# The gate products of a Mamba block on VectorE instead of GpSimd, one state later in its order

### Which function is being tuned?

```python
xz = xn @ w_in
x_in, z = jnp.split(xz, 2, axis=-1)          # 384 channels each
u = silu(conv(x_in) + conv_b)
...
y_ssm = jnp.einsum('bln,bldn->bld', C_ssm, R * S) + u * D_param
return x + y_ssm * jax.nn.silu(z) @ w_out    # y_ssm * silu(z) is the gate product
```

### What was edited?

VectorE makes the three gate products. The first stands behind `states(1)`, the second behind `states(2)`, the third behind `outputs(2)`. GpSimd's loop over the gates is gone; the copy of the values, which stood behind its first gate, now follows its last product for `du_ready`.

```diff
-             (66, "e15c"), (66, "e15d"), (67, "main0a"), (67, "main0b"), (68, "main1a"), (69, "main1b"),
-             (69, "main2a"), (69, "main2b"), (70, "flag"), (72, "mix0"), (72, "mix1"), (72, "ln2")]
+             (66, "e15c"), (66, "e15d"), (67, "main0a"), (67, "main0b"), (68, "main1a"), (68, "gate0"), (69, "main1b"),
+             (69, "main2a"), (69, "gate1"), (69, "main2b"), (69, "gate2"), (70, "flag"), (72, "mix0"), (72, "mix1"),
+             (72, "ln2")]
...
                 du(2)
-                for m in range(ND):
-                    g.wait_ge(pv.free(f"xz{ND + m}"), pv.freed(f"xz{ND + m}"))
+                if i is not None:
+                    g.wait_ge(ao_ready, at(i, "ao_ready", 3))
                     g.sem_inc(waits_apart, 1)
-                    g.wait_ge(main_ready, at(n, "main_ready", m + 1))
-                    g.tensor_tensor(gated[:, m, 0:T2], gated[:, m, 0:T2], zs[:, m, :], ALU.mult).then_inc(gate_ready, 1)
-                    if m == 0 and i is not None:
-                        g.wait_ge(ao_ready, at(i, "ao_ready", 3))
-                        g.sem_inc(waits_apart, 1)
-                        copy_values(1)
+                    copy_values(1)
...
+                def gate(m):
+
+                    taken(f"xz{ND + m}")
+                    v.sem_inc(waits_apart, 1)
+                    v.wait_ge(main_ready, at(n, "main_ready", m + 1))
+                    v.tensor_tensor(gated[:, m, 0:T2], gated[:, m, 0:T2], zs[:, m, :], ALU.mult).then_inc(gate_ready, 1)
+
                 for m in range(ND):
                     yield f"main{m}a"
                     states(m)
+                    if m > 0:
+                        yield f"gate{m - 1}"
+                        gate(m - 1)
                     yield f"main{m}b"
                     outputs(m, y15)
+                yield f"gate{ND - 1}"
+                gate(ND - 1)
```

### What did one profiled run look like?

The page is one execution under the profiler, slowest core; times in us unless marked ns, Lnnn a source line. Parts: engine busy times, 40 slices in busy tenths (PEclk is TensorE's granted clock), DMA queues, the critical chain, the costliest instruction groups (busy, mean ns, idle before and its releaser), DMA issues.

```text
span 8247.4 us, 136637 instructions
## 1 busy us (share of the span) xinstructions
PE 7184.2 (87%) x45893; PEld 4177.5 (51%) x45893; DVE 5918.4 (72%) x10839; ACT 4073.6 (49%) x5175; POOL 1224.3 (15%) x989
## 2 busy tenths in 40 slices
PE   4688888899888889988888988888998888899887
PEld 3345555455555445555454555544555554455554
DVE  3667777776777776777777677777767777776776
ACT  1244455554445555445555544555544555554454
POOL 1101111111111110111111011111111111101111
PEclk8789899999999999999999999999999999999998
DMA  2111122122112212211212211221221122122112
GB/s 55 31 35 38 34 44 49 32 49 49 32 38 46 45 35 49 45 35 39 46 35 46 49 38 34 44 49 32 49 49 33 37 46 49 32 49 49 31 39 45
DMA packets 378835, 342.33 MB, mean 42 GB/s; under 512 B 124834, under 2 KB 368486, under 8 KB 377956
## 3 DMA queue, kind: packets, MB, share of 16 engines
q1 hardware_dynamic: 377956, 331.13, 18.3%
HBM read 215.26 MB, written 135.91 MB: 43 GB/s over the span
## 4 chain that ended last, share of the span: by engine, by line
PE 57%; DVE 24%; issue 9%; ACT 6%; POOL 1%; DVEq 1%; PEldq 0%; DMA 0%; ACTq 0%; SPq 0%; POOLq 0%
PE PS L2138 12%; PE PS L1820 7%; PE PS L1847 7%; PE PS L2043 7%; PE PS L1824 4%; PE PS L1810 4%; DVE decays L1386 3%; ACT big L1295 3%; DVE smax L1738 3%; PE PS L1952 2%; PE PS L2141 2%; PE PS L1865 2%; PE PS L1983 2%; DVE gated L1394 2%; DVE gated L1393 2%
## 5 line engine op out<-in xcount | busy, mean ns | idle before, releaser
L1738 DVE TENSOR_REDUCE smax<-PS 128x1 f32<-128x732 f32 (+1 forms) x2338 | 2114.8, 915 | 1202.1 <-PE PS L2141 778.0
L1295 ACT ACTIVATE big<-PS 128x732 f32<-128x732 f32 (+1 forms) x2304 | 1783.0, 777 | 2392.6 <-PE PS L2141 1562.9
L2138 PE MATMUL PS<-big 96*128 96x366 bf16 (+3 forms) x9284 | 2246.8, 337 | 384.9 <-DVE smax L1738 102.7
L2138 PEld LDWEIGHTS PS<-big 96*128 96x128 bf16 (+3 forms) x9284 | 817.3, 105 | 1690.7 <-issue 565.1
L2141 PE MATMUL PS<-negbig,identb 128*128 128x128 bf16 (+4 forms) x5416 | 1169.5, 217 | 0.0
L2043 PE MATMUL PS<-big,V 128*17 128x366 f32 (+1 forms) x9248 | 985.3, 502 | 45.9 <-issue 25.9
L999 POOL TENSOR_SCALAR V<-Vn 128x384 f32<-128x384 f32 x98 | 152.2, 1553 | 4104.7 <-ACT Vn L1187 3682.5
L2141 PEld LDWEIGHTS PS<-negbig,identb 128*128 128x128 bf16 (+1 forms) x5416 | 568.3, 105 | 169.3 <-issue 45.8
L1820 PE MATMUL PS<-xTE,w_in 128*128 128x366 f32 x816 | 353.9, 562 | 102.3 <-DVE smax L1738 87.2
L1295 ACT ACT_TABLE_LOAD x224 | 287.4, 1283 | 131.9 <-issue 109.6
L1952 PE MATMUL PS<-w_out,gated 128*128 128x192 f32 x1224 | 241.0, 363 | 94.0 <-PEq L1942 60.5
(11 more groups left out here) (286 smaller groups left out, 11437.5 us busy)
## 6 DMA issues: line engine op xcount, KB each, us to landing
big<-scr_qk SPq DMA_DIRECT2D x1188, 91.5 KB, 3.9
scr_qk<-decays SPq DMA_DIRECT2D x132, 411.8 KB, 3.3
scr_tok<-hX SPq DMA_DIRECT2D x34, 567.0 KB
scr_emb<-scr_tok SPq DMA_DIRECT2D x35, 546.8 KB
scr_h<-hY SPq DMA_DIRECT2D x33, 576.0 KB, 3.0
hX<-scr_h SPq DMA_DIRECT2D x32, 576.0 KB, 8.3
hX<-scr_base SPq DMA_DIRECT2D x32, 567.0 KB
inner<-scr_emb SPq DMA_DIRECT2D x34, 480.0 KB
```

What stands on the lines that cost most here:

```text
L1295: a.activation(halves(PT[0:w, GH * (n % 2) + hh, :]), pv.wide(job, w), ACT.Exp).then_inc(pv.free(job), 1)
L1738: v.tensor_reduce(smax[0:w, hd, j:j + 1], pv.wide(job, w), AX.XY, ALU.max).then_inc(pv.free(job), 1)
L2138: ins = t.matmul(pv.slot(job)[0:w, c, 0:CW], lhsT=left[0:n_rows, 128 * j:128 * j + w], rhs=right[0:n_rows, c0:c0 + CW], start=True, stop=l ...
```

### How fast was the old version?

| what | value |
|---|---|
| time, median of 3 runs (lowest to highest) | 8249.43 us (8246.75 to 8253.58) |
| the profiled execution's own time; its span | 8249.99 us; 8247.4 us |
| busy: TensorE, VectorE, ScalarE, GpSimd | 87%, 72%, 49%, 15% |
| chain that ended last: TensorE, VectorE, GpSimd | 57%, 24%, 1% |
| the gate product on GpSimd (L1032), 102 times | 244.9 us, mean 2401 ns |
| the scan of a state on VectorE (L1386), 102 times | 272.4 us, mean 2670 ns |
| copy of the values (L999) between the first two gates, in the turn read below | from 4051.96 us, 1.87 us |
| two starts of the same copy, one turn apart | 4015.90 and 4257.48 us |

### Faster or slower?

The edit hardly moved the run time (-0.23%).

| what | before | after |
|---|---|---|
| time, median of 14 runs each (lowest to highest) | 8248.16 us (8238.10 to 8256.53) | 8228.38 us (8220.51 to 8237.32) |
| ratio after to before, 95% interval | | 0.9977 (0.9969 to 0.9985) |
| profiled execution: time; span | 8249.99 us; 8247.4 us | 8237.32 us; 8235.6 us |

A forecast was written before the change was run, and what follows sets the result against it. VectorE was taken to set the pace at each turn's end; 3.0 - 2.84 + about 0.3 gave roughly 0.4 us more a turn, about 13 us over 32 turns, less a microsecond or so: 8260 us (8240 to 8279 us).

The forecast's parts named there:

- VectorE sets the pace at the end of the turn: End of each turn: VectorE's arrival at the addition counts; TensorE stands still 3.17 us until VectorE frees a PSUM slot.
- Three gate products added, 3.0 us: End of each turn, on VectorE's path: three products of the 0.91 us size, with waits some 3.0 us more.
- Two scans falling from 3.10 to 1.68 us: VectorE's state scans: two beside GpSimd's gates fall back without them, removing 2 x 1.42 = 2.84 us a turn.
- The copy of the values, 0 to 0.5 us: GpSimd's moved copy, at VectorE's first output: holds VectorE up 0 to 0.5 us; before, it cost nothing.
- The sum, 0.4 us more in a turn: Whole turn of 241.6 us: 3.0 - 2.84 + about 0.3, roughly 0.4 us more; about 13 us over 32 turns.
- A microsecond or so less in the first image: First image, where TensorE did wait for the gates: a microsecond or so saved, once.
- The way to the other side, 8230 us: End of turn: copy free, waits hidden, outputs faster; 0.6 us less a turn. Faster by over 0.2% had chance 0.15.

### Why was the prediction wrong?

The prediction was 8260 us (8240 to 8279 us), slightly slower; measured were 8228.38 us, 0.23% faster.

**The main cause.** The gain does not come from the work that moved. The gate products of the first two images, which stand ahead of the loop, lengthen VectorE's program there by 11 instructions, and so every operation in the loop stands 11 places later. In the kernel before, VectorE stopped in each turn between the third convolution's first product and the next row maximum, for 0.47 us where 0.12 us is normal. VectorE was 0.35 us later from there on, and at the full clock TensorE's score products at the end of that stretch came 0.28 us later (8.26 against 7.98 us behind the convolution's product). After the change the same place of the program lies just behind the start of an earlier row maximum of 0.92 us, and no gap is seen there. With twelve semaphore increments ahead of the loop of the kernel before, and nothing moved, the kernel took 8230.67 us; with the gates on VectorE in the loop only, and the program ahead of it as long as before, it took 8245.47 us (before: 8248.16 us). With the whole change and so many increments more that the loop begins 255 instructions later than before, it took 8249.06 us, and with one more, 256 later, 8269.32 us; about 20 us of both are the increments themselves, taken once. In the four kernels with the gap a turn took 242.22 to 242.33 us, in the three without it 241.72 to 241.80 us: 0.5 us, or 16 us in 32 turns, of the 19.8 us measured between the medians. In the two profiled executions, whose spans are 11.8 us apart, 31 turns gave 15.8 us and what follows the last first state 2.45 us, while the first images took 6.45 us more.

**What is shown and what is not.** Shown is that the gap hangs on the place of the operations in VectorE's program, that it comes back after 256 instructions, and that one instruction decides on it. The traces also tie the place to the fetching of instructions. In each of the 32 turns of each of the four traces with the gap, a packet on the second instruction queue (q14) starts 0.65 to 0.97 us behind the start of the delayed row maximum. In the trace with the loop 255 instructions later it starts 1.06 to 1.35 us behind it, and with 11 or 12 there is none there, but one some 3.3 us ahead. In one turn before, it starts at 4216.61 us, and the row maximum at 4215.94 us; the view of the queues from 4216.5 to 4216.8 us:

```profile
q14 instruction: 1, 0.01, 7.1%
```

How this costs 0.35 us is open: the row maximum does not wait for that packet, which starts after it. That the step is 256 is not shown either, as loops that begin 0, 11, 12, 255 and 256 instructions later do not tell a step of 256 from one of 128. The packets point to 128. The pages of the kernel before, and of it with 256 instructions more, have on that queue:

```profile
q14 instruction: 390, 3.19, 0.1%
```

```profile
q14 instruction: 392, 3.21, 0.1%
```

That is two packets of 8.2 KB for 256 instructions, while the 489 packets of 16.4 KB on the first instruction queue stayed 489. And between this gap and a smaller one, 256 instructions earlier in the program, one more packet of that queue moves with the program, at a place without a gap: in the same turn it starts 4.15 us behind the start of a row maximum at the first convolution, as with 256 instructions more, and 0.43 us behind it with 11 more. The Trainium skill (Runtime: NRT & Kernel Launch, section Instruction fetch mechanics) states that instructions are refilled in blocks of 16 KiB, 256 instructions, and that crossing into the next is mostly hidden. The return of the gap after 256 agrees with that, but the packets here are half as large, and 0.35 us of one crossing were not hidden.

At the full clock the gap costs 0.28 us of a turn (8.44 against 8.16 us from the convolution's product to the copy of the self scores). The other 0.2 us show up in the traces as different turns in which TensorE is at 1.2 and not at 2.4 GHz; by the granted clock it was at the lower level for 1458 us of the profiled execution before and 1429 us after. No run separates this part, and the kernels with and without the gap do not differ in it in one direction throughout (1476 us with the loop 255 instructions later, no gap). The first images of the profiled execution after, those ahead of the loop, ended 6.45 us later than before (the loop's first Mamba block begins at 655.21 and not at 648.76 us), and this goes with TensorE's clock, too. From the first Mamba block's first state to the second's it is 199.6 to 199.7 us in the three traces with the gates of the first two images on VectorE, and 193.0 to 193.3 us in the four with these gates on GpSimd. Behind the first block, between 270 and 280 us, the granted clock was 0.50 in those three traces and 0.79 to 0.95 in the four, with TensorE busy throughout before and after. Why it stayed low there is open, and the medians do not show these 6.45 us by themselves (8228.38 us with the whole change, 8230.67 us with twelve increments).

**Point by point.**

- VectorE sets the pace at the end of the turn, TensorE standing still for 3.17 us until VectorE's addition: right in kind. TensorE waits for it before and after, and when the section stayed the same length, nothing was gained there. But 3.17 us was the longest such wait of the trace; the median is 0.67 us before.
- Three gate products added, 3.0 us: a little too large. From the second state to the addition the same turn went from 13.42 to 13.26 us with 2.84 us removed, so the products and their waits took 2.7 us; a good part of the waits is hidden behind the operation ahead.
- Two scans falling from 3.10 to 1.68 us: right to the digit, in the second and the third state of all turns after. The first state's scan, 1.68 us in 30 of 34 images before, became longer for its part (3.1 to 3.3 us in 15 of 34), and the products behind it shorter. The Trainium skill (SBUF — State Buffer, section Terms) states that VectorE and GpSimd hold a shared port pair in turn, for a whole instruction. That agrees with the scan, which took 3.10 us beside a gate and 1.68 us without one.
- The copy of the values, 0 to 0.5 us, taken as 0.3 us: right in kind, 0.2 us (the second state begins 8.46 us behind the first in the median, 8.27 us before).
- The sum, 0.4 us more in a turn: in the section it was 0.06 us (21.72 against 21.66 us), and the run with the gates moved in the loop alone agrees: no measurable change. Some 11 us of the error lie in these terms.
- A microsecond or so less in the first image, where TensorE waited for the gates: the addition behind that block did come 0.85 us earlier after its first state (29.35 against 30.20 us), but the profiled execution then lost 6.45 us in the first images.
- The step that failed: what holds before and behind the section was taken to stay as it is. The sum had no term for what more instructions ahead of the loop do to VectorE's operations in it. That term was worth -0.5 us in a turn, and about 16 us in all.
- The way to the other side, 8230 us, had the right time for the wrong reason: it let the waits hide, the copy cost nothing and the outputs run faster. The section did not become shorter.

### What carries over to other kernels?

When a change's own section is no shorter and the kernel is faster all the same, set the turns of both traces side by side by operation, and look for idle time on an engine that neither data nor a semaphore explains and that stands at the same operation in every turn. Then put a few harmless instructions ahead of the loop of the old kernel: if that gives the gain too, it is the program's layout and not the change, and it is to be had, and to be lost again with the next edit, for nothing. A difference of a quarter of a per cent between two builds of a kernel with a long unrolled loop says little on the edit until such a control has been run.

### What was not expected of the hardware?

- One instruction on VectorE ahead of the loop, run once, moved the kernel from 8249.06 to 8269.32 us, and its turn from 241.72 to 242.33 us.
- Two gaps of the kind stand 256 instructions apart in VectorE's program of the kernel before: 0.47 us ahead of a row maximum, 0.29 us in the mean in the chain of tiny operations. The second is still there after the change, five operations earlier, so the runs say nothing of its price.
- 256 semaphore increments in a row on VectorE took some 21.6 us, 0.084 us each.
